# A two-block float32 sandwich kernel: Strassen's seven block products for half of the second block's gate and up products

## The diff under test

For the last 1024 tokens (groups 2 and 3 together) the gate and up weights of one chunk (the rows of a 2 x 2 matrix of blocks) and the two halves of 256 of the inner dimension are multiplied with x split into the same inner halves and two halves of 512 tokens, by seven products in Winograd's form of Strassen's scheme. The sums of x blocks (right side) are made once by VectorE during group 1; those of weight blocks (left side) by GpSimd for each chunk u, from the raw weights loaded again from DRAM. Each product is 6 matmuls (2 x 128 of the inner dimension, 3 parts) into one of eight banks used in turn. ScalarE and VectorE add the products up to gate and up of both halves. h of chunks 0 to 9 goes to DRAM and is read back by tiles of 128 tokens; the down products of the eight tiles follow after all seven-product chunks, tile by tile, 33 matmuls each. In the first block, the tiles 3 and 4 are no longer transposed on TensorE but, as the later ones were already, by VectorE and a transfer (FIRST_TILES).

The core of the diff:

```diff
+    PSEQ7 = [1, 2, 6, 5, 3, 7, 4]
+    M_AT = {(u, i): 7 * u + n + 1 for u in range(JC) for n, i in enumerate(PSEQ7)}
+    LEFT = [0, 4, 1, 2, 5, 6, 7, 3]
+    SLOT = 2 * P
+    NSLOTS = len(LEFT)
+    RIGHT = {1: (0, 0), 2: (0, 1), 6: (1, 0), 5: (1, 1), 3: (0, 2), 7: (1, 2), 4: (0, 3)}
+    TSEQ = [5, 6, 4, 7]
+    RSEQ = [1, 2, 3, 6, 5, 7, 4]
...
+        S_RING = list(gu_ps) + list(tr_ps) + [y_ps]
+        def m_bank(u, i):
+            return S_RING[(M_AT[u, i] - 1) % 8]
...
+        R_AT = {3: (1, 2), 7: (3,), 8: (6, 5, 7), 9: (4,)}
+        T_AT = {7: (5, 6, 4, 7)}
...
+            def load_left(u):
+                k = 2 * width(u)
+                if u >= 3:
+                    sp.wait_ge(m_done, M_AT[u - 3, 4])
+                elif u == 0:
+                    sp.wait_ge(r_sum, len(TSEQ))
+                    sp.wait_ge(r_lo, RSEQ.index(3) + 1)
+                else:
+                    sp.wait_ge(u2_done, PLAIN * JC)
+                at = u * KC * P
+                for m, s in ((1, 0), (0, 2)):
+                    src = raw[m][:, at:at + 2 * k].rearrange("p (s k) -> p s k", s=2)
+                    sp.dma_start(left_raw(u, s, 2), src).then_inc(l_in[u % 3], 16)
+            def store_h(u, half):
+                sp.wait_ge((h0_done, h1_done)[half], u + 1)
+                dst = h_out[half * GT:(half + 1) * GT, :, u * P:(u + 1) * P].rearrange("r p t -> p r t")
+                src = s_part(("sum0", "sum1")[half], u).rearrange("p (r t) -> p r t", r=GT)
+                sp.dma_start(dst, src).then_inc(h_out_done[half][u % 2], 16)
+            def load_tile(t, part):
+                c0, cn = H_PARTS[part]
+                if t >= 2:
+                    sp.wait_ge(t_lo, 2 * (t - 2) + part + 1)
+                for i in range(2):
+                    sp.wait_ge(h_out_done[t // GT][i], 16 * ((c0 + cn) // 2))
+                sp.dma_start(tile_raw(t)[:, c0 * P:(c0 + cn) * P].bitcast(F32),
+                             h_out[t, :, c0 * P:(c0 + cn) * P]).then_inc(t_in[t % 2][part], 16)
...
+            for u in range(JC - 1):
+                if u == JC - 2:
+                    load_tile(0, 0)
+                    load_tile(1, 0)
+                store_h(u, 1)
+                if u + 3 < JC:
+                    load_left(u + 3)
+                store_h(u, 0)
+            load_tile(0, 1)
+            load_tile(1, 1)
             load_res(XT2 - 2)
             load_res(XT2 - 1)
-            for b in range(XT2 - 4, XT2):
-                store(b)
+            for p in range(2):
+                load_tile(2, p)
+            for t in range(S_TILES):
+                if t + 3 < S_TILES:
+                    load_tile(t + 3, 0)
+                    load_tile(t + 3, 1)
+                store(b + t)
+                if t + 2 < S_TILES - 2:
+                    load_res(b + t + 2)
...
+            def s_bank_free(n):
+                if n > 8:
+                    u, at = divmod(n - 9, 7)
+                    i = PSEQ7[at]
+                    pe.wait_ge({1: p1_copied, 2: gate0_done, 6: u2s_done, 5: up1_done, 3: gate1_done, 7: u3s_done,
+                                4: up0_done}[i], u + 1)
+                elif n > 4:
+                    pe.wait_ge(res_done, TILES + S0 - GT + n - 4)
+                elif n == 1:
+                    pe.wait_ge(s2_done, PLAIN * JC)
+                    pe.wait_ge(p2_done, PLAIN * JC)
+            def strassen(u, i):
+                if i == PSEQ7[0]:
+                    pe.wait_ge(l_lo, u + 1)
+                if u == 0:
+                    pe.wait_ge(r_lo, RSEQ.index(i) + 1)
+                s_bank_free(M_AT[u, i])
+                k = width(u)
+                lhi, llo = (t[:, (LEFT.index(i) - 1) * SLOT:LEFT.index(i) * SLOT] for t in left(u))
+                rhi, rlo = right(i)
+                for c in range(2):
+                    rows, cols = slice(c * k, (c + 1) * k), slice(c * GW, (c + 1) * GW)
+                    for n, (w, xt) in enumerate(((llo, rhi), (lhi, rlo), (lhi, rhi))):
+                        last = nc.tensor.matmul(m_bank(u, i)[0:k, :], w[:, rows], xt[:, cols],
+                                                start=(c == 0 and n == 0), stop=(c == 1 and n == 2))
+                last.then_inc(m_done, 1)
+            def down_tile(t):
+                b = TILES + S0 + t
+                s_bank_free(7 * JC + t + 1)
+                hi, lo = tile_h(t)
+                for part, (c0, cn) in enumerate(H_PARTS):
+                    pe.wait_ge(t_lo, 2 * t + part + 1)
+                    for j in range(c0, c0 + cn):
+                        toks = slice(j * P, (j + 1) * P)
+                        for i, (h, w) in enumerate(((hi, down_lo), (lo, down_hi), (hi, down_hi))):
+                            nc.tensor.matmul(y_bank(b)[:, :], h[:, toks], w[:, j, :],
+                                             start=(j == 0 and i == 0), stop=False)
+                half, r = divmod(t, GT)
+                pe.wait_ge(lasth_lo, (2, 1)[half])
+                hi, lo = last_h(half)
+                toks = slice(r * P, (r + 1) * P)
+                for i, (h, w) in enumerate(((hi, down_lo), (lo, down_hi), (hi, down_hi))):
+                    last = nc.tensor.matmul(y_bank(b)[:, :], h[0:LASTJ, toks], w[0:LASTJ, JC - 1, :],
+                                            start=False, stop=(i == 2))
+                last.then_inc(y_done, 1)
...
-            transpose_x(3)
...
-            transpose_x(4)
...
             for r, chunks in ((0, 2), (1, 2), (0, 1), (1, 1), (2, 3), (3, 3)):
                 for j in range(JC - 3, JC - 1) if chunks > 1 else ():
-                    down2(GROUPS - 1, j, (r,), last_tile=False)
+                    down2(PLAIN - 1, j, (r,), last_tile=(j < JC - 2 and r == GT - 1))
                 if chunks != 2:
-                    down2(GROUPS - 1, JC - 1, (r,))
+                    down2(PLAIN - 1, JC - 1, (r,))
+            for u in range(JC):
+                for i in PSEQ7:
+                    strassen(u, i)
+            for k in range(S_TILES):
+                down_tile(k)
...
+            def left_hi(u):
+                act.wait_ge(l_sum, 4 * (u + 1))
+                act.wait_ge(l_in[u % 3], 32 * (u // 3 + 1))
+                dst = left(u)[0].rearrange("p (s k) -> p s k", k=SLOT)[:, :, 0:2 * width(u)]
+                nc.scalar.activation(dst, left_raw(u, 1, NSLOTS - 1), ACT.Copy).then_inc(l_hi, 1)
+            def copy_p1(u):
+                act.wait_ge(m_done, M_AT[u, 1])
+                if u >= 2:
+                    act.wait_ge(h_out_done[0][u % 2], 16 * (u // 2))
+                k = width(u)
+                nc.scalar.activation(s_part("sum0", u)[0:k, :], m_bank(u, 1)[0:k, :], ACT.Copy).then_inc(p1_copied, 1)
...
+            def tile_hi(t, part):
+                c0, cn = H_PARTS[part]
+                act.wait_ge(t_in[t % 2][part], 16 * (t // 2 + 1))
+                if t >= 3:
+                    act.wait_ge(y_done, TILES + S0 + t - 2)
+                elif t > 0:
+                    act.wait_ge(m_done, M_AT[JC - 1, (2, 5)[t - 1]])
+                cols = slice(c0 * P, (c0 + cn) * P)
+                nc.scalar.activation(tile_h(t)[0][:, cols], tile_raw(t)[:, cols].bitcast(F32),
+                                     ACT.Copy).then_inc(t_hi, 1)
...
+            for u in range(JC):
+                copy_p1(u)
+                silu_gate0(u)
+                if 0 < u < JC - 1:
+                    left_hi(u + 1)
+                if u == JC - 1:
+                    tile_hi(0, 0)
+                    tile_hi(0, 1)
+                silu_gate1(u)
+            last_h_hi(1)
+            last_h_hi(0)
+            tile_hi(1, 0)
+            tile_hi(1, 1)
+            for k in range(S_TILES):
+                if k + 2 < S_TILES:
+                    tile_hi(k + 2, 0)
+                    tile_hi(k + 2, 1)
+                normalise_y(TILES + S0 + k)
...
+            def right_sum(i):
+                m, s = RIGHT[i]
+                dve.wait_ge((g2_done, u2_done)[m], (PLAIN - 1) * JC + 2 * s + 2)
+                for a in (XT2 - 2, XT2 - 1):
+                    dve.wait_ge(x_moved[POS[a] % 2], 64 * (moved(a) // 2 + 1))
+                b11, b12, b21, b22 = (x_quad(k, half).bitcast(F32) for k in range(2) for half in range(2))
+                if i in (6, 4):
+                    dve.wait_ge(r_sum, TSEQ.index(i))
+                p, q = {5: (b12, b11), 6: (b22, right_sum_at(5)), 4: (right_sum_at(6), b21), 7: (b22, b12)}[i]
+                nc.vector.tensor_tensor(right_sum_at(i), p, q, ALU.subtract).then_inc(r_sum, 1)
...
+            def left_lo(u):
+                dve.wait_ge(l_hi, u + 1)
+                hi, lo = (t.rearrange("p (s k) -> p s k", k=SLOT)[:, :, 0:2 * width(u)] for t in left(u))
+                nc.vector.tensor_tensor(lo, left_raw(u, 1, NSLOTS - 1), hi.bitcast(F32), ALU.subtract).then_inc(l_lo, 1)
+            def gate0(u):
+                dve.wait_ge(m_done, M_AT[u, 2])
+                dve.wait_ge(p1_copied, u + 1)
```

(327 more changed lines are left out.)

86 lines of the change are left out of this document (51 added, 35 removed).

## What the kernel has to compute

```python
def ln(x): m = mean(x); v = var(x); return (x - m) / sqrt(v + 1e-5)      # over the last axis

def attn(x):                                   # first block, x (4, 512, 512), weights (1376, 512)
    s = silu(einsum('bsh,ih->bsi', x, w_gate))
    _, idx = top_k(-abs(s), 688)               # the 688 smallest values of each token's 1376
    s = s.at[idx].set(0.0)
    s = s * einsum('bsh,ih->bsi', x, w_up)
    return einsum('bsi,hi->bsh', s, w_down)

def ffn(x):                                    # second block
    return (silu(x @ W_gate.T) * (x @ W_up.T)) @ W_down.T

x = x + ln(attn(ln(x)))
x = x + ln(ffn(ln(x)))                         # 2048 tokens, all float32
```

## Baseline

| | |
|---|---|
| time, median of 3 (lowest to highest) | 744.87 us (744.63 to 745.52) |
| the profiled execution: time, span | 745.35 us, 743.5 us |
| TensorE busy | 731.9 us (98%), 3309 matmuls |
| VectorE busy | 446.9 us (60%) |
| ScalarE busy | 345.0 us (46%) |
| GpSimd busy | 132.7 us (18%) |
| granted TensorE clock, mean | 0.999 |

### Profiler output for the unedited kernel

How to read it: one execution, slowest core, us unless ns; L and a number is a source line. 1 busy time by engine, 2 the same in 40 slices (tenths; PEclk the granted TensorE clock), 3 DMA queues, 4 the chain that set the end, 5 groups by cost and what they waited for, 6 DMA issues and landing times.

```text
span 743.5 us, 9449 instructions
## 1 busy us (share of the span) xinstructions
PE 731.9 (98%) x3309; PEld 616.0 (83%) x3309; DVE 446.9 (60%) x865; ACT 345.0 (46%) x575; POOL 132.7 (18%) x278
## 2 busy tenths in 40 slices
PE   7999999999999999999999999999999999999996
PEld 6888888888888888888888887888878888788885
DVE  6788778887787788887877452533316333151214
ACT  5786577676766676667735221311113112131112
POOL 0432223333332223332210000100001000010001
PEclk9999999999999999999999999999999999999999
DMA  8522335443345553457826112211122111030001
GB/s 274 200 71 69 82 106 135 124 113 82 107 114 132 147 133 84 127 144 208 273 77 209 30 29 57 75 39 29 33 54 86 28 35 29 23 114 28 1 1 56
DMA packets 88610, 69.85 MB, mean 94 GB/s; under 512 B 60368, under 2 KB 72144, under 8 KB 88368
## 3 DMA queue, kind: packets, MB, share of 16 engines
q1 hardware_dynamic: 88560, 69.23, 33.9%
HBM read 42.21 MB, written 16.84 MB: 79 GB/s over the span
## 4 chain that ended last, share of the span: by engine, by line
PE 80%; issue 6%; DVE 5%; ACT 4%; POOL 3%; DMA 1%; SPq 0%; DVEq 0%; POOLq 0%; ACTq 0%
PE gu_ps L554 32%; PE tr_ps L575 12%; PE y_ps L533 12%; PE gu_ps L517 11%; PE tr_ps L517 8%; PE y_ps L575 4%; ACT junk L692 2%; POOL move L1333 1%; POOL thr L1336 1%; DVE below L1057 1%; DVE hT L975 1%; DVE absv L1006 1%; DMA absv<-prod 1%; POOL xrstd L1310 0%; DVE xstat L943 0%
## 5 line engine op out<-in xcount | busy, mean ns | idle before, releaser
L692 ACT ACTIVATE junk<-absv,thr 128x1383 bf16<-128x1383 f32 x96 | 139.1, 1449 | 49.2 <-POOL thr L1336 48.6
L1107 DVE TENSOR_TENSOR prod<-gu_ps,prod 128x512 f32<-128x512 f32 (+1 forms) x44 | 30.3, 689 | 167.4 <-PE gu_ps L554 167.1
L533 PE MATMUL y_ps<-down_hi,hT 128*128 128x512 f32 x352 | 108.9, 390 | 0.0
L745 ACT ACTIVATE prod<-gu_ps 128x512 f32<-128x512 f32 (+1 forms) x44 | 26.2, 595 | 132.6 <-PE gu_ps L554 132.6
L533 PEld LDWEIGHTS y_ps<-down_hi,hT 128*128 128x128 f32 x352 | 66.1, 188 | 14.5
L533 PE MATMUL y_ps<-down_lo,hT 128*128 128x512 f32 x176 | 69.4, 394 | 1.2 <-DVE hT L975 1.2
L517 PE MATMUL gu_ps<-up_hi,xT 128*128 128x460 f32 (+1 forms) x240 | 69.5, 371 | 0.0
L517 PE MATMUL gu_ps<-gate_hi,xT 128*128 128x460 f32 (+1 forms) x232 | 67.2, 371 | 0.0
L1333 POOL TENSOR_SCALAR move<-sgn 128x1 f32<-128x1 f32 x80 | 39.9, 498 | 93.8 <-ACT junk L692 93.7
L1317 POOL TENSOR_TENSOR yrstd<-yvar,half 128x1 f32<-128x1 f32 x32 | 18.6, 581 | 206.3 <-DVE yvar L984 205.3
L554 PE MATMUL gu_ps<-xg_odd,gate_hi 128*128 128x512 f32 (+1 forms) x176 | 54.4, 390 | 0.0
(11 more groups left out here) (137 smaller groups left out, 1526.4 us busy)
## 6 DMA issues: line engine op xcount, KB each, us to landing
absv<-prod SPq DMA_DIRECT2D x64, 176.0 KB, 3.4
xin<-x_scratch SPq DMA_DIRECT2D x18, 256.0 KB, 2.7
xres<-in_L_attn_x SPq DMA_DIRECT2D x16, 256.0 KB, 5.4
x_scratch<-xres SPq DMA_DIRECT2D x16, 256.0 KB, 2.8
xres<-x_scratch SPq DMA_DIRECT2D x14, 256.0 KB, 2.8
out<-xres SPq DMA_DIRECT2D x14, 256.0 KB, 2.1
xin<-in_L_attn_x SPq DMA_DIRECT2D x11, 256.0 KB, 3.4
xT<-xin SPq DMA_DIRECT2D x44, 64.0 KB, 2.4
```

The lines of the kernel that those rows point to most:

```text
L533: last = nc.tensor.matmul(y_ps[:, :], h, w[:, c, :], start=(c == 0 and i == 0), stop=(c == JC - 1 and i == 2))
L692: nc.scalar.activation(junk[:, 0:I + PAD], absv[:, q, A0 - PAD:A0 + I], ACT.Sign, bias=thr[:, q:q + 1], scale=-1.0, accum_out=sgn[:, q:q + ...
L745: nc.scalar.activation(prod[0:k, 0, 0:GW], bank(("g", idx, 0))[0:k, :], ACT.Silu).then_inc(s2_done, 1)
L1107: nc.vector.tensor_tensor(prod[0:k, 0, GW:2 * GW], bank(("u", idx, 0))[0:k, :], prod[0:k, 0, 0:GW], ALU.mult).then_inc(p2_done, 1)
```

## Forecast, written ahead of the run

The prediction took TensorE to bound the second block. It wrote its sum as 744.9 - 15.0 - 0.5 + 4 + 1 = 735.4 us and forecast 735.0 us, range 731.0 to 740.0.

## Timing with the edit

The edit saved 1.5% of the run time.

With the change the kernel takes 734.04 us (733.54 to 734.79), against 745.0 before: the ratio is 0.9853, 95% interval 0.9841 to 0.9865, so 11.0 us (1.5%) faster. The prediction was 735.0 us.

A forecast was written before the change was run, and what follows sets the result against it.

The forecast's parts named there:

- gross gain: Second block, tokens 1024 to 2047: 66 gate and up matmuls fewer at 0.227 us each, 15.0 us saved.
- junctions: Into the first unit (four banks behind the residuals) and into the down products (last h chunks through DRAM): 1 us added.
- A stall of 0.4 us in nine units: Between units: fifth product, gate1 and left_lo take about 3.1 us against 2.7 for two products left; 4 us added.
- left_lo at 2.0 us: VectorE's pass over 1792 columns in each unit, estimated at 2.0 us from 1.22 for 1024 columns and 0.69 for 512.
- Eight early transposes moved off TensorE: First block: eight transposes leave TensorE, VectorE and a transfer take their place; counted as 0.5 us saved.
- The way to slower: In the units, GpSimd's sums stretch VectorE's passes by a third, 11 us a unit; kernel near 749 us; slower overall: 0.09.

## Looking back

### Why the prediction was right

The main cause: the second block is bound by TensorE alone, and the change takes away 66 of its 528 gate and up matmuls for the last 1024 tokens, 0.227 us each, 15.0 us. With the eighth product computed again, and all else of the change kept, the kernel took 744.4 us, as before (744.96 when measured beside it); with the seven products and no stalls it took 729.4. The difference of 15.0 us is that gross gain; the changed kernel, at 734.04, keeps 10.4 of it and loses 4.7 to stalls between the units, the groups of seven products that belong to one chunk.

The forecast's terms, 744.9 - 15.0 - 0.5 + 4 + 1, add up to 734.4 us and not to the 735.4 written there, from which 735 was taken; the slip is small beside the range of 731 to 740. That the sum lies within 0.4 us of the measured time is in part luck, since two terms miss by about 1 us in opposite directions: the stalls took 5.0 us instead of 4, and the separate 1 us for the junctions had no wait of its own.

Step by step:

- **The gross gain, 15.0 us, forecast from the pitch of the matmuls in the chain of waits:** right. The eleven units took 119.96 us with eight products and 104.99 with seven, both without a wait. Using the mean length of a matmul (390 ns) would have given 26 us.
- **A stall of 0.4 us in nine units, because VectorE's low part of the next unit's weights (left_lo) stands behind its sum gate1, and gate1 needs the fifth of seven products; 4 us in all:** the mechanism was right, the size low. Measured: 5.0 us in the trace (109.95 against 104.99), 0.55 us a unit. With left_lo put ahead of gate1, and ScalarE's high part of the same weights (left_hi) ahead of a silu, all of it went, 734.04 to 729.37 us, though VectorE did the same work.
- **left_lo at 2.0 us, estimated from the passes over 512 and 1024 columns:** right when it runs alone (2.02 us), low in the changed kernel, where it mostly took 2.1 to 2.6 because GpSimd's sums ran beside it. Issuing the load that these sums wait for some 3 us earlier gave 2.02 us in nearly every unit and 1.5 us of time. This is the share of the stalls that the forecast did not contain. Without the collision 0.3 us a unit were left, by the trace about half of it because the load of a unit's first weights, which runs beside the matmul before when nothing waits, had to wait too; the forecast did not name that part, and no run tested it alone.
- **The two junctions, from the second group into the first unit and from the last unit into the down products, 1 us:** too much. At neither does TensorE wait: the last product ends and the first down matmul starts at 666.62 us. The residuals that free four of the banks come in time, and h through DRAM is back before the first tile needs it. What the first junction does cost shows two units later: VectorE, still behind from the second group's normalisation and residuals, lets the third unit start 0.6 us late. That is the first of the nine stalls and is in the 5.0 us.
- **Eight early transposes moved off TensorE, 0.5 us:** at most about right, and too small to be shown by the times. The profiled executions reach the start of the second group's last chunk at 542.88 us before, at 542.91 in the changed kernel, and at 542.23 to 542.42 in the three kernels made from it. The kernel with eight products was 0.6 us below before, with an interval that includes no difference.
- **The way to slower, VectorE's passes a third longer beside GpSimd, 11 us of VectorE in a unit:** it happened to some passes only. Those with both inputs in SBUF were stretched where a sum ran beside them, by up to 0.57 us, but seven of the nine passes over 512 columns in a unit read one input from PSUM and stayed at 0.69. VectorE was busy 75.3 us in the last nine units, 8.4 us in each. Its backlog showed at the start of the third unit; the later stalls came from the order of its passes, and with the better order TensorE was not delayed at all.

### What to carry to other kernels

Where the chain of waits is TensorE alone, price a saved matmul by the pitch in that chain, not by its mean length, and then look for the operation on another engine that the next block of products waits for: not only how busy that engine is, but which product its last input comes from, and how many products are left behind it. An operation that needs nothing of the running block (here the split of the next weights) is best put ahead of those that do, on every engine it passes through; here moving it on two engines was worth 4.7 us, almost half of what the whole rewrite had gained. Weights that are only just in time are late: here, as the trace reads, a unit's first matmul took 0.50 us instead of 0.39 when their load could not run beside the matmul before. The separate down phase through DRAM cost TensorE no wait here, because the first tile's h was read back and split before the last unit ended (the split was done at 666.03 us, the down products began at 666.62).

### What the runs showed of the hardware

VectorE and GpSimd slow each other when both read two inputs from SBUF: a VectorE pass over 1792 columns took up to 2.59 us instead of 2.02, and a GpSimd sum over 256 columns 2.51 instead of 0.74, ending 0.59 us after the pass that it met. With the load for these sums issued earlier, so that they mostly ran at other times, the pass took 2.02 us in every unit in which none ran beside it. VectorE passes with one input in PSUM were not affected (0.69 us in all of these runs). The Trainium skill's page "SBUF — State Buffer", section "Who interferes with whom", says that a VectorE instruction with two SBUF inputs contends with a GpSimd instruction that reads SBUF; the timelines agree. That whoever issues first has the shared ports for its whole instruction, the same section says of VectorE's two-port modes; the timelines show the like for these passes, in the 2.51 us above.
